# Where the row maxima of a two-layer attention kernel travel, and where its first unit gets its numbers from

**Trace summary.** How to read it: one execution, slowest core, us unless ns; L and a number is a source line. 1 busy time by engine, 2 the same in 40 slices (tenths; PEclk the granted TensorE clock), 3 DMA queues, 4 the chain that set the end, 5 groups by cost and what they waited for, 6 DMA issues and landing times.

```text
span 1028.9 us, 18607 instructions
## 1 busy us (share of the span) xinstructions
PE 883.6 (86%) x6423; PEld 522.4 (51%) x6423; DVE 726.2 (71%) x2085; ACT 538.8 (52%) x1194; POOL 272.7 (27%) x393
## 2 busy tenths in 40 slices
PE   5688989888789896997898899998887799978994
PEld 5445555454588662342342343344342243777994
DVE  4677777987366484876887777977857684686665
ACT  1245555545555324675676657666554565432341
POOL 5023333426313351303210011000105310425333
PEclk9599999999989857898897868879777695888998
DMA  8354633111112404233331201211262110102214
GB/s 256 90 144 125 166 104 97 51 43 33 45 60 60 139 29 135 99 114 127 107 96 43 65 11 54 76 37 49 77 203 73 47 25 2 38 26 63 60 40 125
DMA packets 68805, 83.21 MB, mean 81 GB/s; under 512 B 8374, under 2 KB 44214, under 8 KB 68392
## 3 DMA queue, kind: packets, MB, share of 16 engines
q1 hardware_dynamic: 40744, 47.16, 15.6%
q10 hardware_dynamic: 24672, 28.05, 8.7%
q0 software_dynamic: 3296, 6.82, 2.1%
HBM read 52.86 MB, written 37.80 MB: 88 GB/s over the span
## 4 chain that ended last, share of the span: by engine, by line
PE 55%; DVE 14%; DMA 10%; SPq 6%; ACT 5%; issue 5%; POOL 3%; another core or an unknown queue 1%; ACTq 1%; DVEq 0%; POOLq 0%
PE pv L1815 14%; PE st L1792 8%; PE ring L1783 7%; DMA Qs<-Ms 5%; PE ring L1929 5%; SPq L1191 4%; PE ring L1696 4%; PE st L1914 3%; ACT Et L1553 3%; DVE ring L2105 3%; DVE M L2101 2%; PE ring L1716 2%; PE st L1922 2%; PE pv L1922 2%; PE st L1907 1%
## 5 line engine op out<-in xcount | busy, mean ns | idle before, releaser
L1553 ACT ACTIVATE Et<-st 128x512 f32<-128x512 f32 (+3 forms) x768 | 373.4, 545 | 226.9 <-PE st L1792 207.3
L2108 DVE TENSOR_REDUCE M<-ring 128x1 f32<-128x512 f32 x256 | 161.5, 685 | 68.0 <-PE ring L1783 65.6
L2101 DVE TENSOR_REDUCE M<-ring 128x2 f32<-128x512 f32 x256 | 161.7, 685 | 43.3 <-PE ring L1783 35.6
L1815 PE MATMUL pv<-Et,Va 128*32 128x256 f32 (+3 forms) x1536 | 157.4, 468 | 4.2 <-POOL Et L1343 2.8
L2105 DVE CUSTOM_DVE_ANT_0 ring<-ring,maskw 128x128 f32<-128x128 f32 (+3 forms) x256 | 121.9, 510 | 52.0 <-PE ring L1783 49.9
L1792 PE MATMUL st<-Qs,RKT 32*128 32x512 f32 x256 | 86.2, 601 | 24.6 <-DMA Qs<-Ms 15.3
L1815 PE MATMUL pv<-Et,RV 128*32 128x256 f32 x1024 | 104.4, 489 | 2.9 <-ACT PVs L1560 2.8
L1783 PE MATMUL ring<-Kbd,Qs 128*128 128x128 f32 (+3 forms) x256 | 91.4, 385 | 16.7 <-DMA Kbd<-Dk 12.0
L1792 PE MATMUL st<-Qs,Kbd 128*128 128x512 f32 (+3 forms) x256 | 89.0, 371 | 13.0 <-DMA Qs<-Ms 6.3
L1792 PE MATMUL st<-Qs,KT 32*128 32x512 f32 x256 | 83.2, 588 | 18.5 <-DMA Qs<-Ms 18.5
L1343 POOL TENSOR_SCALAR_AFFINE_SELECT Et<-Et 128x256 f32<-128x256 f32 x128 | 53.4, 422 | 139.9 <-ACT Et L1553 138.7
(11 more groups left out here) (288 smaller groups left out, 1373.2 us busy)
## 6 DMA issues: line engine op xcount, KB each, us to landing
Qs<-Dq SPq DMA_DIRECT2D x48, 256.0 KB, 2.7
Xd<-Xd ACTq DMA_DIRECT2D x8, 1056.0 KB, 5.4
Dq<-hq SPq DMA_DIRECT2D x24, 256.0 KB, 3.0
Dk<-hk SPq DMA_DIRECT2D x16, 256.0 KB, 3.4
Kbd<-Dk SPq DMA_DIRECT2D x64, 64.0 KB, 2.5
KT<-Dk SPq DMA_DIRECT2D x16, 256.0 KB, 2.9
L1W<-in_L1W ACTq DMA_DIRECT2D x2, 2048.0 KB, 12.1
Dq<-Xq SPq DMA_DIRECT2D x12, 256.0 KB, 3.1
```

What stands on the lines that cost most here:

```text
L1553: e.activation(Et[s // 2 % 4][:, j % 2, q0:512], bank(ph)[:, q0:512], ACT.Exp, scale=SCALE).then_inc(exp_done, 1)
L1815: ins = nc.tensor.matmul(pv[32 * j:32 * j + 32, cols], v, Et[s // 2 % 4][:, j % 2, cols], start=first and (l == 0 or what == "pva"), stop= ...
L2101: e.tensor_reduce(M[i][:, t, j, :], bank(ph)[:, :].rearrange("p (two n) -> p two n", two=2), AX.X, ALU.max).then_inc(mx_red, 1)
L2108: e.tensor_reduce(M[i][:, t, j, 0:1], bank(ph)[:, 0:n], AX.X, ALU.max).then_inc(mx_red, 1)
```

**Starting point.**

| | before |
|---|---|
| time, median of 3 runs (lowest to highest) | 1033.31 us (1021.58 to 1035.26) |
| time of the profiled execution | 1030.91 us |
| its span | 1028.9 us |
| busy: TensorE, VectorE, ScalarE, GpSimd | 883.6, 726.2, 538.8, 272.7 us |
| chain of waits, share by engine | TensorE 55%, VectorE 14%, DMA 10%, SyncE's queue 6%, ScalarE 5% |
| of it, the transfer of maxima Qs<-Ms, and its issue (SPq L1191) | 5.0% and 4.4% |
| second layer's st products, first and last start | 376.0 and 878.6 us |

**Task.**

```python
# layer 0: causal attention
qkv = x @ Wqkv.T
dots = jnp.einsum('bhid,bhjd->bhij', q, k) * scale      # masked above the diagonal
attn = jax.nn.softmax(dots, axis=-1)
out = jnp.einsum('bhij,bhjd->bhid', attn, v)            # then @ Wout.T + bout
...
# layer 1: self attention, then recurrent attention
ctx = jnp.einsum('bhst,bhtd->bhsd', jax.nn.softmax(q k * SCALE), v)
output = _lin(_merge_heads(ctx), Wo, bo)
rq = _split_heads(_lin(output, Wrq, brq))
rk = _split_heads(_lin(past_states, Wrk, brk)); rv = _split_heads(_lin(past_states, Wrv, brv))
rattn = jax.nn.softmax(jnp.einsum('bhsd,pbhtd->pbhst', rq, rk) * SCALE, axis=-1)
rctx = jnp.einsum('pbhst,pbhtd->pbhsd', rattn, rv)
recursive_output = _merge_heads(rctx).mean(axis=0)
gate = jax.nn.sigmoid(_lin(jnp.concatenate([output, recursive_output], -1), Wg, bg))
output = output * (1.0 - gate) + recursive_output * gate
```

**Modification.**

- "mput": the rows of Ms are laid out by maximum row instead of by head, and one transfer fills one row of all four heads, with a stride of 32. A first-layer or self unit has 2 transfers instead of 4, a rec unit has 4 as before.
- The second half of a unit begins at step 35 instead of 34 in the first layer and 40 instead of 36 in the second; "mT" follows the maxima after 2 steps instead of 3 in the second layer, and the other steps of `STEPS1` move with them.
- Queries and keys of unit 0 are made by two products with rearranged weights (u0), and scaled and split in place, without a way over DRAM. The warm-up products on ones between go from 24 to 12, and 14 come in between the layers.
- "stage" is cut into pieces, a transfer each, a step or two apart. The second layer's self keys have four buffers instead of three.
- The recurrent queries take the attention's output transposed straight from a product (with the bias as a column), instead of from a turn of the product.
- Of the second layer's expert weights, W2 is loaded in a phase of its own at step 250 instead of with the others.

```diff
-KPREP, QPREP, FRONT, BACK = (3, 4), 0, (10, 12), (34, 36)
-AFTER_MAX, FINISH = (2, 3), (2, 5)
+KPREP, QPREP, FRONT, BACK = (3, 1), (0, 2), (10, 12), (35, 40)
+AFTER_MAX, FINISH = (2, 2), (2, 3)
...
-WARM = (8, 6, 3, 24)
+WARM = (8, 6, 3, 12, 14)
...
-STEPS1 = {("self", 1): 41, ("rec", 0): 111, ("self", 2): 169, ("rec", 1): 239, ("self", 3): 297, ("rec", 2): 367, ("rec", 3): 431,
+STEPS1 = {("self", 1): 35, ("rec", 0): 112, ("self", 2): 163, ("rec", 1): 239, ("self", 3): 291, ("rec", 2): 367, ("rec", 3): 434,
           ("blend", 0): 263, ("blend", 1): 391, ("blend", 2): 503, ("rows", 0): 331, ("route", 0): 406, ("route", 1): 522,
-          ("route", 2): 556, "weights": 424, "past": 59, ("ln", 1): 22, ("ln", 2): 148, ("ln", 3): 276, ("mod", 0): 100,
-          ("mod", 1): 124, ("mod", 2): 148, ("mod", 3): 172, "wipe": 60, "keys": 92, "first": 480, "experts": 550}
+          ("route", 2): 560, "weights": 430, "weights2": 250, "past": 59, ("ln", 1): 22, ("ln", 2): 148, ("ln", 3): 276, ("mod", 0): 100,
+          ("mod", 1): 124, ("mod", 2): 148, ("mod", 3): 172, "wipe": 60, "keys": 84, "first": 480, "experts": 554}
...
-        do("stage", l, b, k)
+        yield from stage(l, b, k)
+
+    def stage(l, b, k):
+        for piece in range(6 if l == 0 or L1_SEQ[k][0] == "self" else 3):
+            do("stage", l, b, k, piece)
+            yield
...
         do("oT1", b, k)
+        yield from wait(3)
+        do("outT", b)
+        yield from wait(3)
+        do("rq", b, k2)
         yield from wait(2)
+        do("split", 1, b, k2)
+        yield from wait(2)
+        for _ in stage(1, b, k2):
+            yield from wait(2)
...
+    do("k0")
+    do("q0")
+    for what in ("pq", "pk", "vp"):
         do(what, 0, 0, 0)
     do("warm", 3)
-    do("stage", 0, 0, 0)
+    do("k0put")
+    do("split", 0, 0, 0)
+    for _ in stage(0, 0, 0):
+        pass
     do("brow", 2)
     do("brow", 3)
...
-                    for j in range(4):
-                        e.dma_start(q[32 * j + 24:32 * j + 24 + wide, :].bitcast(F32),
-                                    Ms[l][u % 2][4 * wide * j:4 * wide * j + 4 * wide, :]).then_inc(m_in[u % 2], 16)
+                    for m in range(wide):
+                        e.dma_start(q[24 + m:128:32, :].bitcast(F32), Ms[l][u % 2][16 * m:16 * m + 16, :]).then_inc(m_in[u % 2], 16)
...
+                elif what == "k0":
+                    act.wait_ge(misc_full, filled(ph))
+                    e.activation(U0k[:, :], bank(ph)[:, :], ACT.Identity, scale=u0[:, 259:260], bias=u0[:, 260:261]).then_inc(u0_in, 1)
+                elif what == "q0":
+                    act.wait_ge(misc_full, filled(ph))
+                    e.activation(U0q[:, :], bank(ph)[:, :], ACT.Copy, scale=u0[:, 257:258]).then_inc(u0_in, 1)
+                elif what == "k0put":
+                    act.wait_ge(z_kbd, 1)
+                    act.wait_ge(*taken(("k0",)))
+                    for j in range(2):
+                        s = slice(32 * j, 32 * j + 32)
+                        e.activation(Kbd[0][s, j, :], K0[s, :], ACT.Copy).then_inc(k0_put, 1)
...
-                    pe.wait_ge(*taken(("outs", b)))
-                    turn(lambda t: outs[b % 2][:, t * 128:(t + 1) * 128])
+                    pe.wait_ge(*taken(("oT1", b, L1_SEQ.index(("self", b)))))
+                    pe.wait_ge(ld["wo1"], 16)
+                    nc.tensor.matmul(bank(ph)[:, :], wo[1][:, :], oT[:, :], start=True, stop=True).then_inc(misc_full, 1)
...
+                elif what in ("k0", "q0"):
+                    pe.wait_ge(*taken(("hT", 0, 0)))
+                    pe.wait_ge(ld["u0"], 16)
+                    n0 = 128 if what == "k0" else 0
+                    nc.tensor.matmul(bank(ph)[:, :], u0[:, n0:n0 + 128], hT[:, :], start=True, stop=True).then_inc(misc_full, 1)
...
+                elif what in ("k0", "q0"):
+                    dve.wait_ge(misc_full, filled(ph))
+                    dve.wait_ge(u0_in, 1 if what == "k0" else 2)
+                    settle()
+                    step(high(T0[:, :], bank(ph)[:, :]))
+                    settle()
+                    if what == "k0":
+                        e.scalar_tensor_tensor(K0[:, :], T0[:, :], u0[:, 258:259], U0k[:, :], ALU.mult, ALU.add).then_inc(dve_took, 1)
+                        dve.wait_ge(*taken(ph))
+                    else:
+                        e.scalar_tensor_tensor(Qs[0][:, :], T0[:, :], u0[:, 256:257], U0q[:, :], ALU.mult, ALU.add).then_inc(dve_took, 1)
+                        dve.wait_ge(*taken(ph))
+                elif what == "k0put":
+                    dve.wait_ge(z_kbd, 1)
+                    for j in range(2, 4):
+                        s = slice(32 * j, 32 * j + 32)
+                        e.tensor_copy(Kbd[0][s, j, :], K0[s, :]).then_inc(k0_put, 1)
...
+    kind = np.where(rows < 24, rows // 8, 3)
+    wide = 8 * (np.arange(128) // 32) + rows % 8
+
+    def signs(low):
+        return [np.where(kind == 3, 0.0, np.where(kind == low, -1.0, 1.0)), (kind == low).astype(np.float64)]
+
+    wt = a["L0_attn_Wqkv"].T
+    arrays["u0"] = np.concatenate([wt[:, wide], wt[:, 128 + wide]] + [c.astype(np.float32)[:, None] for c in (
+        *signs(1), *signs(2), np.where((rows == 24) | (rows == 25), -1.0, 0.0), *[np.zeros(128)] * 3)], axis=1)
```

More of the change, by code:

```diff
@@ L16 @@
 F, E = 512, 8
-NQ = 4
+NQ, NK = 4, 4
 SCALE = DH ** -0.5
@@ L125, in ones_ahead @@
         return 0
-    if ph[2] < 2:
-        return 2 if ph[4] % 2 == 0 else 0
-    return 0
+    return (3, 1)[ph[2]] if ph[2] < 2 and ph[4] % 2 == 0 else 0
 def weight_set(l, n):
@@ L232, in normal @@
     def normal(l, u):
-        yield from wait(FINISH[l] if (l, u) != (1, 31) else 0)
+        yield from wait(FINISH[l] if (l, u) not in ((0, 15), (1, 31)) else 0)
         do("norm", l, u)
@@ L275, in epi_self @@
         do("oT1", b, k)
+        yield from wait(3)
+        do("outT", b)
+        yield from wait(3)
+        do("rq", b, k2)
         yield from wait(2)
+        do("split", 1, b, k2)
+        yield from wait(2)
+        for _ in stage(1, b, k2):
+            yield from wait(2)
         do("outs", b)
[L278 to L281, removed]
         yield
-        do("split", 1, b, k2)
-        yield
-        do("stage", 1, b, k2)
     def epi_rec(b, k):
@@ L495, in prep_next @@
         yield
-        for what in ("pq", "pk", "vp", "split"):
+        for what in ("pq", "pk", "split"):
             do(what, 1, 0, 0)
             yield
-        do("stage", 1, 0, 0)
+        do("vp", 1, 0, 0)
+        for _ in stage(1, 0, 0):
+            pass
         yield
@@ L525, in layer1_weights, with layer1_weights2 @@
         do("w1")
+        yield
+    def layer1_weights2():
+        do("w1b")
         yield
@@ L591, in pipeline @@
                 starts.setdefault(16 * u + KPREP[l], []).append(kprep(l, u, unit))
-                starts.setdefault(16 * u + QPREP, []).append(qprep(l, u, unit))
+                starts.setdefault(16 * u + QPREP[l], []).append(qprep(l, u, unit))
             starts.setdefault(16 * u + FRONT[l], []).append(front(l, u, unit))
@@ L615, in plan @@
     do("brow", 1)
-    for what in ("pq", "pk", "vp", "split"):
+    do("k0")
+    do("q0")
+    for what in ("pq", "pk", "vp"):
         do(what, 0, 0, 0)
     do("warm", 3)
-    do("stage", 0, 0, 0)
+    do("k0put")
+    do("split", 0, 0, 0)
+    for _ in stage(0, 0, 0):
+        pass
     do("brow", 2)
     do("brow", 3)
-    do("ldq", 0, 0)
-    do("ldk", 0, 0)
     at = STEPS0
@@ L633, in plan @@
     do("between")
+    do("warm", 4)
     where = {s: k for k, s in enumerate(L1_SEQ)}
-    at, prep = STEPS1, []
+    at, prep, fast = STEPS1, [], []
     for k, (kind, b) in enumerate(L1_SEQ):
         if k:
-            prep.append((at[kind, b], epi_self(b, where["self", b], k) if kind == "rec" else prep_qkv(1, b, k)))
+            (fast if kind == "rec" else prep).append((at[kind, b], epi_self(b, where["self", b], k) if kind == "rec" else prep_qkv(1, b, k)))
         if kind == "rec" and b < 2:
             prep.append((at["blend", b], epi_rec(b, k)))
-    prep += [(at["rows", 0], token_rows(1, 0)), (at["weights"], layer1_weights()), (at["past"], past_prep())]
+    prep += [(at["rows", 0], token_rows(1, 0)), (at["weights"], layer1_weights()), (at["weights2"], layer1_weights2()), (at["past"], past_prep())]
     prep += [(at["ln", b], ln_stats(f"late{b}", [b], 3)) for b in range(1, NB)]
     prep += [(at["mod", b], modulation(b)) for b in range(NB)]
-    pipeline(1, L1_UNITS, prep, [(4, leftovers()), (at["wipe"], wiping()), (at["keys"], past_keys()),
+    pipeline(1, L1_UNITS, prep, fast + [(4, leftovers()), (at["wipe"], wiping()), (at["keys"], past_keys()),
                                  (at["route", 0], in_turn(slow(token_rows(1, 1)), route(1, 0))),
@@ L651, in plan @@
     return order
-MISC = {"modcol", "modrow", "hT", "pq", "pk", "vp", "mT", "norm", "oT0", "proj0", "oT1", "outs", "outT", "rq", "oTr",
```

(79 more changed lines are left out.)

3 lines of the change are left out of this document (2 added, 1 removed).

**After the run.** The edit saved 5.4% of the run time.

The kernel after takes 969.11 us (median of 10 runs, 963.14 to 972.91) against 1028.36 us for the kernel before on the same chips (10 runs, 1014.61 to 1036.11). The ratio is 0.9455, with a 95% interval of 0.9411 to 0.9499: 5.5% faster. The profiled execution of after took 958.26 us, 11 us less than the median, so its stretches are a few us short of the typical ones.

A forecast was written before the change was run, and what follows sets the result against it. The prediction took TensorE to bound the attention stages, with only idle time and the clock to lose. Its terms, 25 + 9 + 8 - 6 = 36 us saved, gave 996 us, between 970 and 1020.

The forecast's parts named there:

- The largest term: Second scores' wait for the transfer of the maxima, 40.2 us in 25 waits: 25 us counted as gone.
- the clock's term: Fewer gaps raise TensorE's granted clock; of 0.19 missing in the second layer a small part counted, 8 us.
- The start: Unit 0's first scores, begun at 28.26 us, can begin near 16 with products in place; 9 us counted.
- The two costs: Later second half where the second layer drains, 4 us; shorter wait before the turn of the maxima, 2 us.
- The 2 us: Cost of the shorter wait before the turn of the maxima, which had 9.3 us of waits.
- The way to be slower: Turn waits 1 us for VectorE in 32 later units, clock stays low, staging delays maxima: 1056 us; over 2% slower 0.05.

**Why the prediction was right in direction and too small.**

The main cause of the 59 us is that the second scores no longer wait for the transfer of the row maxima: TensorE loses less idle time, and its products run at a higher granted clock. Put into the kernel before without the rest (but with a fourth key buffer, an earlier normalisation and shifted steps that keep its order), the transfers by row and the second half four steps later took it from 1029.9 to 971.5 us, as far as the whole change did (969.1). The waits for the maxima in the second layer's attention fell from 33.8 us to 1.8. Undoing both parts in the changed kernel cost 35.5 us and undoing the later second half alone 14.5; undoing the transfers alone gave 13.8 us more, with an interval that overlaps that of the changed kernel.

The largest term was right in its mechanism: 40.2 us of waits for the maxima, of which 25 were to go. All but 0.3 went. TensorE's idle time in the second layer's attention fell by less, 19.8 us, because other waits took part of it over, as the prediction had said of the engines behind TensorE.

The step that failed is the size of the clock's term: "of 0.19 missing in the second layer I count a small part, 8 us". With the two parts alone in the old kernel, the products of that stretch took 35.2 us less, 432.1 instead of 467.3, at a granted clock of 0.87 instead of 0.78. In the changed kernel they took 47.7 us less, 419.6 at 0.89, in an execution 11 us faster than the median. A wait of 1.60 us in the old trace shows the link: eight pv products (exponentials times values) that took 0.64 us ahead of it took 1.08 behind it, for about 10 us. Behind 16 of 20 such waits of over 0.5 us the clock fell in this way, behind 4 it did not. The test is the old kernel with products on ones laid into the gaps: its clock rose to 0.89 and its own products took 425.7 us, with the transfers untouched. It gained only 0.9% for that, because the fillers took 57.1 us themselves. Taking the waits away was thus worth more than their length on the list: where 32.0 us of them went, the stretch got 55.1 us shorter, and 35.2 of these stood in the time of the products and not among the waits. How much of the clock each wait costs stays open: with the transfers alone undone in the changed kernel, 1.7 us of these waits stood in the stretch, and the clock was 0.85 even so.

The start was counted at 9 us, and the first scores did begin 8.7 us earlier. How much of that reaches the end is not shown, and the runs give no sign that it is much. The second layer's first scores began 7.3 us earlier in the changed kernel, but 5.5 us earlier with the old start too, once the maxima went by row; and that kernel, without the new start, was as fast in all (971.5 and 969.1 us). Two executions with the same first layer began the second one 5.7 us apart, so smaller differences cannot be told.

The two costs were counted at 4 and 2 us. The drain behind the second layer's attention grew by 2.3. The 2 us were for the shorter wait before the turn of the maxima, set against 9.3 us of waits for VectorE; but those were the first layer's turns, whose step the change leaves as it was. In the second layer, where the step was shortened, the turns waited 7.1 us in 9 waits after, and none was listed before; with the step left at 3 in the old kernel they waited 1.1. So this term was too small. The way to be slower, a wait of 1 us for VectorE at each turn, does exist: with the second half at step 36 again, 22 turns waited 15.4 us in all.

So 996 us was 27 us too high. Five of these are the kernel before, which took 1028.36 us in ten runs and not the 1033.31 that the sum started from; the rest is a gain of 59 us where 36 were forecast. The time lies 0.9 us below the range's lower end; as a share of the kernel before (970 of 1033.31, 0.939) that end lies below the measured 0.9455. With 35.2 for the clock instead of 8, the prediction's sum would have been 25 + 9 + 35.2 - 6 = 63, or 970 us. That this comes so near is partly luck, since the start and the idle time were counted too high and the turn too low.

Open: without the two parts, the rest of the change was still worth 25 us (1029.9 to 1004.65), and on top of them it is worth nothing that the runs can tell (971.5 and 969.1). In the profiled execution without the two parts, which was 9 us slower than its median, the second layer's attention took 500.4 us instead of 525.2, and the wait for the maxima was 17.7 instead of 33.8. That the turn's earlier step does this, by shortening the same wait, is argued and not shown. Nor is it known why undoing the transfers alone costs time in a stretch where their waits hardly return. Taking out the warm products and the separate load of W2 from the changed kernel gave 977.97 us, with overlapping intervals.

**What to carry to other kernels.**

Where the granted clock is well below full in a stage that TensorE bounds, price a short wait that recurs by the clock as well as by its length: compare the mean of one product group ahead of such a wait and behind it. Hide the wait by order (start the consumer some steps later, send fewer transfers) before filling it: here the fillers took 57.1 us and replaced only 19.4 of idle time. And an earlier first unit is worth only what is still there at the end of the stage: read the gain at the next stage's first instruction, in several executions, and not at the first product.

**What the runs showed of the hardware that was not expected.**

A transfer of the maxima costs SyncE's queue 0.617 us by head and 0.526 us by row (medians), at the same 16 rows in a rec unit, so that four in a row took, for example, 2.73 us in the kernel before and 2.21 us after. And the low clock needs no further gap to stay: the kernel before ends its second layer's attention with TensorE busy all the time at half the clock, behind a wait of 0.77 us for the maxima that ended at 846.8 us. This is its window from 850 to 878.6 us:

```profile
850.00:878.60 28.60, 28.56 (x160) 11.08 (x157) 13.47 (x55) 15.64 (x31) 2.22 (x4) 0.50 0.01 2
```

A full busy share is therefore no sign of a full clock. What would have raised it there was not tried.
